# A two-layer graph network on one core: edge words gathered three at a time, a copy on ScalarE, a last norm without TensorE, and a threshold search in base four

**Profile.** How to read it: one execution, slowest core, us unless ns; L and a number is a source line. 1 busy time by engine, 2 the same in 40 slices (tenths; PEclk the granted TensorE clock), 3 DMA queues, 4 the chain that set the end, 5 groups by cost and what they waited for, 6 DMA issues and landing times. The chain is left out here.

```text
span 8004.5 us, 108535 instructions
## 1 busy us (share of the span) xinstructions
PE 6309.6 (79%) x28341; PEld 4672.6 (58%) x28342; DVE 3541.1 (44%) x8441; ACT 2029.3 (25%) x4596; POOL 3846.6 (48%) x4049
## 2 busy tenths in 40 slices
PE   2788887787876499976588888877198998899699
PEld 2555555555554377743366666665166776677587
DVE  3211113333332444423354455555766666678510
ACT  1123440000010144421022222222012345675022
POOL 1467777777777111157777777776110000001221
PEclk9998888888887699988788899988599999998599
DMA  4777678999995111157766677776288888665510
GB/s 157 250 238 233 226 227 307 347 342 342 343 345 196 35 41 66 52 177 238 233 228 232 224 239 241 239 240 214 66 258 253 258 257 242 206 207 164 170 57 18
DMA packets 597800, 1682.66 MB, mean 210 GB/s; under 512 B 114929, under 2 KB 340072, under 8 KB 507933
## 3 DMA queue, kind: packets, MB, share of 16 engines
q1 hardware_dynamic: 323928, 955.14, 35.2%
q0 software_dynamic: 190752, 655.07, 25.7%
q10 hardware_dynamic: 82889, 69.96, 2.9%
HBM read 1071.30 MB, written 610.89 MB: 210 GB/s over the span
## 5 line engine op out<-in xcount | busy, mean ns | idle before, releaser
L723 POOL DMA_INDIRECT rows_ring<-h_rows,src_idx x1660 | 1726.9, 1040 | 652.5 <-issue 505.4
L1966 POOL DMA_INDIRECT x_sb<-xn_rows,src_tile x1563 | 1538.2, 984 | 486.3 <-issue 448.6
L816 PE MATMUL agg_ps_sum<-agg_rows,agg_sel_w 128*128 128x257 f32 x3080 | 988.4, 469 | 278.2 <-DMA agg_rows<-edge_rows 185.9
L2740 PE MATMUL sums_ps_sum<-x_sb,sums_weighted 128*125 x4124 | 968.5, 389 | 139.7 <-DVE sums_weighted L2704 105.4
L2740 PEld LDWEIGHTS sums_ps_sum<-x_sb,sums_weighted 128*125 128x125 f32 x4124 | 756.2, 189 | 351.7 <-issue 235.9
L2704 DVE SCALAR_TENSOR_TENSOR sums_weighted<-x_sb 128x125 f32 x2062 | 720.3, 349 | 381.0 <-PE sums_ps_sum L2740 271.9
L816 PEld LDWEIGHTS agg_ps_sum<-agg_rows,agg_sel_w 128*128 128x128 f32 x3080 | 528.9, 215 | 517.3 <-issue 376.3
L792 DVE TENSOR_TENSOR agg_sel<-iota,dst_item 128x1280 bf16<-128x1280 f32 x166 | 250.4, 1509 | 874.3 <-PE agg_ps_sum L817 873.4
L2670 POOL DMA_INDIRECT node_tops<-tops,last_edge x98 | 94.9, 969 | 972.2 <-DMA x_sb<-row_lots 971.8
L1628 POOL DMA_INDIRECT dst_terms<-terms,first_edge x98 | 95.9, 979 | 643.1 <-ACT mlp_xn L1811 616.3
L2267 PE MATMUL mix_ps_f<-mix_w,mix_ht 128*128 128x256 f32 x1600 | 399.2, 406 | 0.9 <-ACT mix_ht L2305 0.9
(11 more groups left out here) (602 smaller groups left out, 10888.8 us busy)
## 6 DMA issues: line engine op xcount, KB each, us to landing
row_lots<-x_sb SPq DMA_DIRECT2D x195, 1048.0 KB, 5.2
x_sb<-row_lots SPq DMA_DIRECT2D x195, 1048.0 KB
edge_rows<-rows_ring POOLq DMA_DIRECT2D x154, 1290.0 KB, 5.9
agg_rows<-edge_rows SPq DMA_DIRECT2D x154, 1290.0 KB
fin_z<-sums SPq DMA_DIRECT2D x97, 642.5 KB, 3.8
sums<-sums_z ACTq DMA_DIRECT2D x500, 112.4 KB, 5.7
rows_ring<-h_rows,src_idx POOLq DMA_INDIRECT x1660
ctx_xt<-xn_turned SPq DMA_DIRECT2D x100, 256.0 KB, 3.7
```

What stands on the lines that cost most here:

```text
L723: pool.indirect_dma_start(self.ring[:, s, i, :], None, self.table, bass.IndirectOffsetOnAxis(g.src_idx[:, item:item + 1], 0)).then_inc(sel ...
L816: pe.matmul(ps[:, bass.ds(off, W)], sel_w[:, u, j, :], tiles[:, j, 0:W], start=False, stop=False, skip_group_check=True)
L1966: pool.indirect_dma_start(self.ring[:, s, i, :], None, g.xn_rows, bass.IndirectOffsetOnAxis(g.src_tile[:, tile:tile + 1], 0)).then_inc(sel ...
L2740: pe.matmul(ps[0:M, bass.ds(bank, SW)], weighted[:, s + j, :, :].rearrange("p n w -> p (n w)"), rows[:, bass.ds(off, SW)], start=False, st ...
```

**Timings so far.**

| what | before |
|---|---|
| time, median of 3 (lowest to highest) | 7983.47 us (7974.31 to 8047.31) |
| time and span of the profiled execution | 8006.37 us, 8004.5 us |
| busy share of the span: PE, DVE, ACT, POOL | 79%, 44%, 25%, 48% |
| 0 to 50 us (`load_inputs`): DMA | busy share 1.02, 344 GB/s |
| 50 to 118 us (`item_tables` up to the last gather): POOL busy, DMA | 37.43 us, busy share 0.28 |
| `attention`, 5682 to 5735 us: DVE busy, POOL busy | 50.83 us, 11.61 us |
| last norm: first and last operation | 7333.30 us, 7474.89 us |
| last norm, 7340 to 7475 us: PE, DVE, POOL, ACT busy | 123.21, 102.02, 64.05, 30.52 us of 135 |
| the same: granted PE clock, DMA | 0.50; busy share 0.58, 195 GB/s |
| last norm: ends of two PE rounds in steady state | 7460.63 us and 7463.08 us |
| the same: two scaling operations (DVE) that no addition overlaps | 0.73 us |
| four SCALAR_TENSOR_TENSOR of 128x256 in SBUF (DVE, from 7322.44 us) | 1.67 us |
| `select`, 7475 to 7560 us: DVE busy, DMA | 36.93 us, busy share 0.48 |

**Task.**

```python
edge_index = jnp.stack([src, dst])
xn = _layernorm(x, axis=-1)
x = x + _L0_gnn_ref(xn, ..., src, dst, edge_weight) + ...
...
# softmax over the incoming edges of a node (_L1_gnn_ref)
e = jax.nn.leaky_relu(al_src[src] + al_dst[dst], NEG_SLOPE)
emax = jax.ops.segment_max(e, dst, num_segments=n)
ee = jnp.exp(e - emax[dst])
...
# the last block (_L1_ffn_ref), called with _layernorm(x)
weights = (jnp.einsum('bsd,do->bso', x, wr) + br)[..., 0]
_, idx = jax.lax.top_k(weights, k)         # k = 6250 of 12500
sel_idx = idx[:, :kk]                      # kk = 6249
h = jax.nn.gelu(jnp.einsum('bkd,dh->bkh', sel, w1) + b1)
y = (jnp.einsum('bkh,hd->bkd', h, w2) + b2) * w_sel[..., None]
processed = jnp.zeros_like(x).at[batch_idx, sel_idx].set(y)
return processed + x
```

**Patch.** Four parts. (1) `load_inputs` also writes the edge words to a table `edge_words` whose rows hold the 128 sources, 128 destinations and 128 weights of one tile of edges; `item_tables` gathers such a row by one indirect DMA for each group, and TensorE starts on a group when its words are converted. (2) In `attention` the reordering copy of `top` goes from GpSimd to ScalarE. (3) The last norm has a function of its own: ScalarE scales the rows, VectorE multiplies them by the router's column with a running sum, and TensorE does nothing. (4) `select` tries three candidates at each of 16 steps, two bits a step, in place of one at each of 31.

```diff
@@ -265,14 +265,20 @@
                     act.dma_start(to[0:EDGE_TILES - 1, :], what[0:full].rearrange("(t p) -> t p", p=P)).then_inc(copied, 16)
                     act.dma_start(to[EDGE_TILES - 1:EDGE_TILES, 0:EDGE_TAIL],
                                   what[full:EDGES].rearrange("(t p) -> t p", t=1)).then_inc(copied, 16)
+                for i, what in enumerate((g.given["src"], g.given["dst"], g.given["edge_weight"].bitcast(I32))):
+                    act.dma_start(g.edge_words[0:EDGE_TILES - 1, i * P:(i + 1) * P], what[0:full].rearrange("(t p) -> t p", p=P)).then_inc(copied, 16)
+                    act.dma_start(g.edge_words[EDGE_TILES - 1:EDGE_TILES, i * P:i * P + EDGE_TAIL],
+                                  what[full:EDGES].rearrange("(t p) -> t p", t=1)).then_inc(copied, 16)
                 act.wait_ge(pads_set, 4)
                 for to, pad in ((g.dstP, pad_dst), (g.wP, pad_w)):
                     for t in range(EDGE_TILES, ALL_TILES):
                         act.dma_start(to[t:t + 1, :], pad[:, :]).then_inc(copied, 16)
                 for to, pad in ((g.srcP, pad_src), (g.dstP, pad_dst), (g.wP, pad_w)):
                     act.dma_start(to[EDGE_TILES - 1:EDGE_TILES, EDGE_TAIL:P], pad[:, EDGE_TAIL:P]).then_inc(copied, 16)
-
-                n = 9 + 2 * (ALL_TILES - EDGE_TILES)
+                for i, pad in enumerate((pad_src[:, EDGE_TAIL:P], pad_dst[:, EDGE_TAIL:P], pad_w[:, EDGE_TAIL:P].bitcast(I32))):
+                    act.dma_start(g.edge_words[EDGE_TILES - 1:EDGE_TILES, i * P + EDGE_TAIL:(i + 1) * P], pad).then_inc(copied, 16)
+                n = 18 + 2 * (ALL_TILES - EDGE_TILES)
                 flat = g.dst_terms.rearrange("(p a) c -> p (a c)", p=P)
                 width = flat.shape[1]
                 for a in range(0, width, 1024):
@@ -345,13 +351,13 @@
         ctl = ph.sb("ctl", [P, ITEM_GROUPS], I32)
         code_ready, code_moved = ph.sem("code_ready"), ph.sem("code_moved")
         tile_of = g.tile_of
-        rs = ph.sb("rs", [P, ITEM_COLS], I32)
-        rd = ph.sb("rd", [P, ITEM_COLS], I32)
-        rf = ph.sb("rf", [P, 3, ITEM_COLS])
+        words = ph.sb("words", [P, ITEM_GROUPS, 3, P], I32)
+        rf = ph.sb("rf", [P, 2, ITEM_COLS])
         ps = ph.psum("ps", [P, 512])
         pt = ph.psum("pt", [P, 2, 512])
         T = TILE_GROUPS
         tail = EDGE_TILES - 1 - (T - 1) * P
+        GATHERS = -(-ITEM_GROUPS // 1)
         with nc.Block() as block:
             @block.scalar
             def _(act):
@@ -375,10 +381,9 @@
                 pool.wait_ge(rows_ready, 1)
                 for k in range(ITEM_GROUPS):
-                    for to, what in ((rs, g.srcP), (rd, g.dstP), (rf[:, 2, :], g.wP)):
-                        at = to[:, k * P:(k + 1) * P]
-                        pool.indirect_dma_start(at, None, what, bass.IndirectOffsetOnAxis(tile_of[:, k:k + 1], 0)).then_inc(gathered, 16)
-                pool.wait_ge(gathered, 16 * 3 * ITEM_GROUPS)
+                    pool.indirect_dma_start(words[:, k, :, :].rearrange("p w e -> p (w e)"), None, g.edge_words,
+                                            bass.IndirectOffsetOnAxis(tile_of[:, k:k + 1], 0)).then_inc(gathered, 16)
+                pool.wait_ge(gathered, 16 * GATHERS)
             @block.vector
             def _(dve):
@@ -410,13 +415,12 @@
                 dve.tensor_copy(g.blk_end[:, :], starts[0:1, 1:NODE_BLOCKS + 1])
                 dve.tensor_scalar(ctl[:, :], block_of[:, :], 1.0, None, ALU.add).then_inc(code_ready, 1)
                 dve.tensor_scalar(base_of[:, :], block_of[:, :], float(P), None, ALU.mult).then_inc(step, 1)
-                dve.wait_ge(gathered, 16 * 3 * ITEM_GROUPS)
+                dve.wait_ge(gathered, 16 * GATHERS)
                 dve.wait_ge(step, n.up())
                 for k in range(ITEM_GROUPS):
                     at = slice(k * P, (k + 1) * P)
-                    dve.tensor_copy(rf[:, 0, at], rs[:, at])
-                    last_op = dve.tensor_scalar(rf[:, 1, at], rd[:, at], base_of[:, k:k + 1], None, ALU.subtract)
-                last_op.then_inc(tables, 1)
+                    dve.tensor_copy(rf[:, 0, at], words[:, k, 0, :])
+                    dve.tensor_scalar(rf[:, 1, at], words[:, k, 1, :], base_of[:, k:k + 1], None, ALU.subtract).then_inc(tables, 1)
                 for k in range(ITEM_GROUPS):
                     at = slice(k * P, (k + 1) * P)
                     dve.wait_ge(turned, k + 1)
@@ -428,12 +432,13 @@
             def _(pe):
                 pe.wait_ge(counted, 1)
                 pe.matmul(ps[:, 0:NODE_BLOCKS + 1], g.ones[:, :], cnt[:, :], start=True, stop=True).then_inc(summed, 1)
-                pe.wait_ge(tables, 1)
                 for k in range(ITEM_GROUPS):
+                    pe.wait_ge(tables, k + 1)
                     if k >= 2:
                         pe.wait_ge(kept, k - 1)
-                    for j in range(3):
-                        mm = pe.transpose(pt[:, k % 2, j * P:(j + 1) * P], rf[:, j, k * P:(k + 1) * P], g.ident[:, :])
+                    for j in range(2):
+                        pe.transpose(pt[:, k % 2, j * P:(j + 1) * P], rf[:, j, k * P:(k + 1) * P], g.ident[:, :])
+                    mm = pe.transpose(pt[:, k % 2, 2 * P:3 * P], words[:, k, 2, :].bitcast(F32), g.ident[:, :])
                     mm.then_inc(turned, 1)
@@ -2495,8 +2500,6 @@
             @block.gpsimd
             def _(pool):
                 pool.memset(g.cols[:, EDGE_TILES:ALL_TILES, :], 0.0).then_inc(pads_set, 1)
-                pool.wait_ge(e_half, 1)
-                pool.tensor_copy(mixed[:, :, :], top[:, :, :].rearrange("q h j -> q j h")).then_inc(tops_ready, 1)
             @block.tensor
             def _(pe):
@@ -2531,6 +2534,8 @@
                 for tt in range(RUN):
                     act.wait_ge(turned, tt + 1)
                     act.activation(al[:, :, tt * P:(tt + 1) * P], ps_in[0:RUNS, tt % 2, :, :], ACT.Copy).then_inc(kept, 1)
+                act.wait_ge(e_half, 1)
+                act.activation(mixed[:, :, :], top[:, :, :].rearrange("q h j -> q j h"), ACT.Copy).then_inc(tops_ready, 1)
                 act.wait_ge(e_ready, 1)
                 act.activation(al[:, :, :], al[:, :, :], ACT.Exp).then_inc(e_done, 1)
                 for tt in range(RUN):
@@ -3023,6 +3028,100 @@
+def norm_last(nc, g):
+    SLOTS = 5
+    assert GROUPS % SLOTS == 0
+    with phase(nc, "last") as ph:
+        w_loaded, shift_set, scaled, added_back, dotted = (ph.sem(s) for s in ("w_loaded", "shift_set", "scaled", "added_back", "dotted"))
+        rows_out = [ph.sem(f"rows_out{u}") for u in range(SLOTS)]
+        added_out = ph.sem("added_out")
+        rows = RowMoments(ph)
+        shift = ph.sb("shift", [P, TILES])
+        wr = ph.sb("wr", [P, C])
+        xn = ph.sb("xn", [P, SLOTS, GROUP, C])
+        junk = ph.sb("junk", [P, SLOTS, GROUP, C])
+        with nc.Block() as block:
+            @block.vector
+            def _(dve):
+                def ready(part):
+                    at = slice(part * RowMoments.PART, (part + 1) * RowMoments.PART)
+                    rows.invert(dve, part)
+                    dve.scalar_tensor_tensor(shift[:, at], rows.mean[:, at], -1.0, rows.rstd[:, at], ALU.mult, ALU.mult).then_inc(shift_set, 1)
+                def body(k):
+                    for u in range(SLOTS):
+                        dve.wait_ge(scaled, SLOTS * k + u + 1)
+                        if k >= 1:
+                            dve.wait_ge(dotted, SLOTS * (k - 1) + u + 1)
+                        for j in range(GROUP):
+                            t = (SLOTS * k + u) * GROUP + j
+                            op = dve.scalar_tensor_tensor(junk[:, u, j, :], xn[:, u, j, :], 1.0, wr[:, :], ALU.mult, ALU.mult,
+                                                          accum_out=g.router[:, t, :])
+                        op.then_inc(dotted, 1)
+                rows.row_stats(dve, g, 0)
+                ready(0)
+                dve.wait_ge(w_loaded, 16)
+                for part in range(MOMENT_PARTS):
+                    if part + 1 < MOMENT_PARTS:
+                        rows.row_stats(dve, g, part + 1)
+                    body(2 * part)
+                    if part + 1 < MOMENT_PARTS:
+                        ready(part + 1)
+                    body(2 * part + 1)
+            @block.scalar
+            def _(act):
+                def body(k):
+                    for u in range(SLOTS):
+                        gi = SLOTS * k + u
+                        if k >= 1:
+                            act.wait_ge(rows_out[u], 16 * k)
+                            act.wait_ge(added_back, gi + 1 - SLOTS)
+                            act.wait_ge(dotted, gi + 1 - SLOTS)
+                        for j in range(GROUP):
+                            t = gi * GROUP + j
+                            op = act.activation(xn[:, u, j, :], x_block(g, t), ACT.Identity, bias=shift[:, t:t + 1], scale=rows.rstd[:, t:t + 1])
```

(107 more changed lines are left out.)

**Effect.** New time over old: 0.9885, so faster.

The changed kernel took 7897.95 us (median of 3; 7888.79 to 7923.24) where the one before took 7983.47 us. The ratio is 0.9885, 95% interval 0.9851 to 0.992: 1.15% faster. Run again in five rounds beside the kernel before it took 7916.62 us against 8002.99 us, ratio 0.9898 (0.9881 to 0.9915). The profiled execution of after has a span of 7921.4 us; that of before had 8004.5 us.

A forecast was written before the change was run, and what follows sets the result against it. Barriers close four stages, so what a stage ends earlier comes off the time: 22 + 11 + 25 + 21 = 79 us, giving 7904 us, put at 7900 since dot products may be less hindered; range 7868 to 7940 us.

The forecast's parts named there:

- the second copy of the edge words: Starting stage: its DMA engines are full, so 2.4 MB read and 2.4 MB written in 512 B pieces add about 10 us.
- Tables: Tables stage: 13 gathers replace 39, removing 26 x 1.25 = 32 us; net 22 us after the longer starting stage.
- Attention: Attention: GpSimd's copy and VectorE's addition took turns; with the copy on idle ScalarE, 11.4 us go.
- Last norm: Last norm: without TensorE's 50 rounds, VectorE hindered by GpSimd sets about 117 us in place of 142, saving 25 us.
- the unhindered stage: Last norm if GpSimd did not slow VectorE: about 100 us, with 100 dot products of about 0.48 us each.
- Search: Threshold search: 16 steps of about 3.0 us (48 us) replace 31 of 2.23 us (69 us), saving 21 us.
- The stores of the last norm: Last norm: stores need as much as GpSimd's additions with pauses, about 80 us, under the stage's 100 us unhindered.
- The sum: Whole kernel: 22 + 11 + 25 + 21 = 79 us saved; chance 0.53 of over 1% faster, 0.45 of within 1%.

**Why the prediction was right.**

It forecast 7900 us, between 7868 and 7940, by four stage terms of 22, 11, 25 and 21 us. The kernel took 7897.95 us; the profiles give 22.5, 11.4, 23.9 and 23.4 us. The 83 us are four separate savings. 13 gathers in place of 39 take 31.4 us off the tables stage and the second copy of the edge words gives 8.9 back; a GpSimd copy of 11.6 us no longer stops an addition of VectorE (11.4 us); the 50 rounds of TensorE that set the last norm are gone and VectorE's 118 us take their place (23.9 us); and 16 search steps take 45.3 us where 31 took 68.9 (23.4 us with what surrounds them). In two of the four the forecast rests on VectorE and GpSimd standing in each other's way, and there the direction was read rightly in both.

- **Tables, forecast 22 us net, measured 22.5.** A gather costs GpSimd about 1.25 us with its issue, however wide its rows: 512 bytes or 1536 bytes a row both 0.94 us. 26 fewer take 31.4 us off the stage (32 forecast), the second copy of the edge words adds 8.9 us (10 forecast) to a starting stage whose DMA engines were full at 343 GB/s. With the plain table of sources left out, a sixth of the copies, the next stage began 2.5 us earlier. That points to the bytes as the cost, though the same stage varies by 1.8 us from profile to profile.
- **Attention, forecast 11.4 us, measured 11.4.** An 18.54 us addition on VectorE beside an 11.61 us copy on GpSimd is a 7 us addition that waits for the copy. With the copy put back on GpSimd alone it was 18.45 us again. The Trainium skill says so in its page SBUF — State Buffer, under Who interferes with whom: a VectorE instruction with two inputs in SBUF contends with a GpSimd instruction that reads SBUF, and one waits for the whole of the other. The trace agrees, to 6.92 us left of 18.45 after the 11.53 us copy.
- **Last norm, forecast 117 us, measured 117.7, by luck.** The forecast took the dot product, with its two operands in SBUF, to be held up by GpSimd's additions, because the old vector pass, which scaled the rows, had been (753 ns on the mean where it takes about 370 alone). It was: dots beside an addition took 1.47 us, others 0.42. With the additions left out every dot took 0.42 us and the stage 83.3 us, so 34 us of the 117.7 are these turns. But the forecast had put the unhindered stage at about 100 us and the hindrance at 17: a dot was put at 0.48 us and follows the other after 0.35, and the wait for GpSimd is twice what was added. Two errors of 17 us cancel. How many of the 50 additions hold up a dot had not been worked out: 35 of the 100 dots were held, each for 1.05 us longer, and with a ring of ten buffers in place of five it was 45 and the stage 125.1 us. The same section of the Trainium skill's page says that a VectorE instruction with one SBUF input outside the 2-port modes does not contend; the statistics, which have one, took 6.62 us for 20 with two additions beside them and 6.63 us with none. The reason that the forecast gave, two operands in SBUF, doesn't fit its own example: the old pass reads one tensor and two columns, and 37 of its 100 operations were held all the same, most to about 1.37 us (median of all 0.41 us, longest 1.39). What sets that pass apart from the statistics, no run here shows.
- **Search, forecast 21 us, measured 23.4.** A step was put at 3.0 us and took 2.85. The 0.24 us between the starts of two counts is less than the 0.33 us the forecast had taken; with seven counts in place of three a step took 3.85 us, 0.25 us for each count more.
- **What was not on the list.** ScalarE's copy of the tops took 12.03 us, not the 6 us of an operation of its size, and it cost nothing since VectorE needs 39 us in the same time. The pick stage behind 124 us of idle TensorE took what it had before (434.9 and 435.2 us). The stores of the last norm, which the forecast put at about 80 us, set no end in the changed kernel; with GpSimd's additions left out they did, and of the 34 us saved up to the last dot 28 reached the next stages.
- **The sum.** 81.2 us in the changed stages and 83.1 us between the two spans. The forecast left it nearly open whether the gain would pass 1% (0.53 against 0.45), and it came out just above: 1.15%, and 1.02% in five more rounds, with intervals that reach to both sides of 1%.

**What to carry to other kernels.**

When a vector operation is two or three times as long as its like, see what GpSimd does in that time. Moving the one copy from GpSimd to an idle ScalarE gave back its whole 11.4 us; moving all 50 additions there gave 10 of 34 us, since ScalarE became the limit. Where GpSimd must stay, place its work beside operations that the trace shows unhindered, as the statistics here, and not by the number of inputs alone: the scaling pass with one tensor was held up too. Count the held operations one by one, since a mean hides them and a busy time counts overlaps once. Ask of a deeper ring not only whether a producer waits but when its consumers will run: with ten buffers in place of five the last norm was 7.4 us slower. Ask also what stands behind the limit that you remove: it was the stores when the dots ran free, and the load of x when the tables stage had become short. In a program of barriers read each stage by itself, since the untouched 7 ms vary by more than most changes are worth.

**What the runs showed of the hardware that was not expected.**

- ScalarE's copy of 121 x 6656 words took 12.03 us when it read with a stride of 1664 words and 5.75 us when it read and wrote in order. The Trainium skill's page SBUF — State Buffer, in the box on SBUF cachelines under Door 1: The DMA port swizzle, states lines of 16 bytes and a penalty for each access that goes to a new one; the trace agrees, with 2.1 times the time; the size of a line no run here shows.
- An indirect gather of 128 rows takes GpSimd 0.94 us for 512 bytes a row and for 1536.
- A DMA of 64 words stood 8.1 to 8.5 us in ScalarE's queue behind a large copy in 512-byte pieces while the DMA engines were full, and 2.4 to 5.3 us when x was not being loaded; the engine's next DMA started only then. The same kind of DMA took 0.6 to 0.7 us when it was among the first six of the queue.
- The words of the first of 13 gathers were there 12.5 us after its issue with a semaphore for each gather, and 7.6 us in a version that also loads x at that time; those of the last came within 3.8 us in the changed kernel.
